# Attention in bursts of three, three and two scores with three gaps, items in a shared ring of banks, and a new order of loads and of GpSimd's work

### What is the reference?

```python
def _mha(x, ctx, mask, qw, qb, kw, kb, vw, vb):          # H = 16 heads of 16
    q = _split_heads(x @ qw + qb)
    k = _split_heads(ctx @ kw + kb)
    v = _split_heads(ctx @ vw + vb)
    scores = jnp.einsum('bqhd,bkhd->bhqk', q, k) / np.sqrt(D // H)
    if mask is not None:
        scores = scores + mask
    probs = jax.nn.softmax(scores, axis=-1)
    out = jnp.einsum('bhqk,bkhd->bqhd', probs, v)
    return out.reshape(x.shape[0], x.shape[1], D)

ca = _mha(input_tensor, ctx_tensor, ctx_attn_mask, ...)   # cross
x = _self_output(ca, input_tensor, ...)                   # product, residual, layer norm
sa = _mha(x, x, None, ...)                                # self
x = _self_output(sa, x, ...)
inter = gelu(x @ fi_w + fi_b); x = _self_output(inter, x, ...)
# then top-2 of 8 experts: silu(h @ w1) * (h @ w3) @ w2, added to h
```

### What does the change do?

The 64 scores of a unit go in eight blocks of eight: a burst of three scores and three maxima, a group of values, a burst of three and three, two items back to back, a burst of two and two, a group of values. Items and scores share a ring of four banks, handed out in the order of the program; the maxima keep three banks. Two maxima of each eight swap places, so that the row blocks still alternate. ScalarE and VectorE follow the same bursts; the moments of the norms and the gelu weights' conversions move to bursts. The load of x is issued three units ahead, at the end of a unit's loads; context and mask are loaded behind the parts of the queries and keys; GpSimd's last norm is cut in two, with the maxima's split between the halves.

```diff
-SCORE_BANKS, MAX_BANKS, MISC_BANKS = 3, 3, 1
+RING_BANKS, MAX_BANKS = 4, 3
+BLOCK_OF = ((0, 1, 2), (3, 4, 5), (6, 7))
+BLOCKS, BURSTS = H * QT // 8, 3 * H * QT // 8
...
-PERIOD_ITEMS = {0: [">k0"], 2: [">q0"], 4: ["<at3"], 6: ["<tb1"], 8: [">k1"], 10: ["<o0"],
-                12: ["<o1"], 14: [">q1"], 16: ["at0"], 18: [">v0"], 20: [">v1"], 22: ["at1"],
-                24: [">>in0"], 26: ["tb0"], 28: [">>in1"], 30: ["at2"]}
-X_MOMENTS = {7: 0, 8: 1, 9: 2, 10: 3, 11: 4}
-SUM_MOMENTS = {13: 0, 15: 1, 16: 2, 18: 3, 19: 4}
+BLOCK_ITEMS = ((">k0", ">q0"), ("<at3", ">k1"), ("<tb1", "at0"), ("<o0", "<o1"),
+               (">q1", ">v0"), ("at1", ">v1"), ("tb0", ">>in0"), ("at2", ">>in1"))
+X_MOMENTS = {1: (0,), 3: (1,), 4: (2,), 5: (3,), 7: (4,)}
+SUM_MOMENTS = {11: (0,), 12: (1, 2), 13: (3,), 14: (4,)}
...
-POOL_ITEMS = [">k0", ">q0", "<tb1", "max2", ">k1", ">>norm", "max3", ">q1", "<finish", ">max0",
-              ">>ctx0", ">>ctx1", ">>in0", "tb0", ">>in1", ">>resid", ">max1"]
+POOL_ITEMS = [">k0", ">q0", "max2", ">k1", "<tb1", "max3", ">>norm", ">resid", ">q1", "<scaled",
+              ">max0", "<shifted", "tb0", ">>in0", ">>ctx0", ">>ctx1", ">>in1", ">max1"]
...
+def places(units):
+    order = [(name.strip(">"), shifted(name, 0)) for name in START_ITEMS]
...
+        for block, items in enumerate(BLOCK_ITEMS):
+            for burst, scores in enumerate(BLOCK_OF):
+                order += [(8 * block + e, u) for e in scores]
+                if burst == 1:
+                    order += [(name.strip("<>"), shifted(name, u)) for name in items
+                              if present(name, before, after, after2)]
...
+        bank[key] = (n % RING_BANKS, None if first else order[n - RING_BANKS])
...
-    def max_place(m):
-
+    def max_place(n):
+
+        m = n ^ 1 if n % 8 in (4, 5) else n
         return m // 16, m // 8 % 2, m // 2 % 4, m % 2
...
             def period(u, par, now, before, after, after2):       # loads
...
-                if after2:
-                    if after2[0]:
-                        load_ctx(after2[1])
-                    load_x(u + 2, *after2)
                 if after:
-                    load_mask(u + 1, 1 - par, *after)
                     keep_parts(u + 1, 0, 0)
                     keep_parts(u + 1, 1, 0)
+                    load_mask(u + 1, 1 - par, *after)
                     load_stack(u + 1, 1 - par, 0, 0)
...
                 load_maxima(u, par, 2)
+                if after2 and after2[0]:
+                    load_ctx(after2[1])
...
                     store(u - 1, *before)
+                if u + 3 < len(units):
+                    load_x(u + 3, *units[u + 3])
...
             def period(u, par, now, before, after, after2):       # TensorE
-                for s in range(SLOTS):
-                    g, kt, i = s // 8, s // 2 % 4, s % 2
-                    if s % 8 == 0:
-                        pe.wait_ge(nm_in, 64 * (u * NG + g + 1))
-                    for half in range(2):
-                        score(u, 2 * s + half, par)
-                    for m in (2 * s + LEAD, 2 * s + LEAD + 1):
...
-                    for name, place, _ in banks[s]:
-                        item(...)
-                    if s % 2:
...
+                for block in range(BLOCKS):
+                    if block % 2 == 0:
+                        pe.wait_ge(nm_in, 64 * (u * NG + block // 2 + 1))
+                    (e0, m0), (e1, m1), (e2, m2) = of_burst(BLOCK_OF[0])
+                    score(u, e0, par)
+                    score(u, e1, par)
+                    highest(m0)
+                    highest(m1)
+                    score(u, e2, par)
+                    highest(m2)
+                    if block:
+                        values(u, (2 * block - 1) // QT, (2 * block - 1) % QT, par)
+                    elif before:
+                        values(u - 1, NG - 1, QT - 1, 1 - par)
+                    (e0, m0), (e1, m1), (e2, m2) = of_burst(BLOCK_OF[1])
+                    score(u, e0, par)
+                    highest(m0)
+                    score(u, e1, par)
+                    score(u, e2, par)
+                    highest(m1)
+                    highest(m2)
+                    for name in BLOCK_ITEMS[block]:
+                        if present(name, before, after, after2):
+                            item(name.strip("<>"), *whose(name, u, now, before, after, after2))
+                    (e0, m0), (e1, m1) = of_burst(BLOCK_OF[2])
+                    score(u, e0, par)
+                    score(u, e1, par)
+                    highest(m0)
+                    highest(m1)
+                    values(u, 2 * block // QT, 2 * block % QT, par)
```

More of the change, by code:

```diff
@@ L91, in present, with shifted @@
     return True
[L94 to L121, removed]
+def shifted(name, u):
+    return u + (2 if name.startswith(">>") else 1 if name.startswith(">") else
+                -1 if name.startswith("<") else 0)
+def places(units):
+    order = [(name.strip(">"), shifted(name, 0)) for name in START_ITEMS]
+    starting = len(order)
+    for u, now in enumerate(units):
+        before = units[u - 1] if u else None
+        after, after2 = (units[u + n] if u + n < len(units) else None for n in (1, 2))
+        for block, items in enumerate(BLOCK_ITEMS):
[4 more added lines that the diff above has]
+                              if present(name, before, after, after2)]
+    order += [(name, len(units) - 1) for name in END_ITEMS]
+    bank, stage, held = {}, {}, []
+    for n, key in enumerate(order):
+        first = n < RING_BANKS or starting <= n < starting + RING_BANKS
+        bank[key] = (n % RING_BANKS, None if first else order[n - RING_BANKS])
+        if isinstance(key[0], str) and kind_of(key[0]) in STAGED:
+            stage[key] = (len(held) % STAGES, held[-STAGES] if len(held) >= STAGES else None)
+            held.append(key)
+    return bank, stage
 def positive(count):
@@ L296, in whose, with max_bank @@
         return (u, *now)
[L298 to L309, removed]
-    def max_place(m):
+    def max_bank(u, n):
+        return MAXIMA + (u * 64 + n) % MAX_BANKS
+    def max_place(n):
+        m = n ^ 1 if n % 8 in (4, 5) else n
         return m // 16, m // 8 % 2, m // 2 % 4, m % 2
@@ L468, in start @@
                         load_ctx(1)
+                load_x(2, *units[2])
                 for g in range(2):
@@ L539, in split, with item @@
                     .then_inc(lo_made, 1)
-            def item(name, stage, u, cross, b):
+            def item(name, u, cross, b):
                 kind = kind_of(name)
+                stage = stage_of.get((name, u), (None,))[0]
                 n = int(name[-1]) if name[-1].isdigit() else 0
@@ L582, in item @@
                         .then_inc(res_made, 1)
-                elif kind == "finish":
-                    finish(pool, u, cross)
+                elif kind == "scaled":
+                    finish_scaled(pool, u, cross)
+                elif kind == "shifted":
+                    finish_shifted(pool, u, cross)
             def gelu_weights_low(n):
@@ L615, in start, with staged_frees @@
                 for name in ("in0", "in1", "k0", "q0", "k1", "q1"):
-                    item(name, places[name], 0, *now)
+                    item(name, 0, *now)
                 low_of_weights(range(3, 8))
                 pool.wait_ge(rows_folded, 2)
-                for name in ("resid", "max0", ">in0", ">in1", ">ctx0", ">ctx1", ">resid", "max1"):
+                for name in ("resid", "max0", ">in0", ">in1", ">ctx0", ">ctx1", "max1"):
                     if name[0] == ">":
-                        item(name.strip(">"), places.get(name), 1, *after)
+                        item(name.strip(">"), 1, *after)
                     else:
-                        item(name, places.get(name), 0, *now)
+                        item(name, 0, *now)
             def period(u, par, now, before, after, after2):
-                places = {name: stage for slot in period_banks(before, after, after2)
-                          for name, _, stage in slot}
                 for name in POOL_ITEMS:
                     if present(name, before, after, after2):
[L630 to L633, removed]
+                        item(name.strip("<>"), *whose(name, u, now, before, after, after2))
+                    if not after and name in ("max3", "<shifted"):
+                        gelu_weights_low(("max3", "<shifted").index(name))
             def end(u, now):
-                for name, _, stage in end_banks():
+                for name in END_ITEMS:
                     if kind_of(name) in STAGED:
-                        item(name, stage, u, *now)
-                A["last_finish"] = lambda eng: finish(eng, u, now[0])
+                        item(name, u, *now)
+                A["last_finish"] = lambda eng: (finish_scaled(eng, u, now[0]),
+                                                finish_shifted(eng, u, now[0]))
             run(pool, start, period, end)
```

(171 more changed lines are left out.)

21 lines of the change are left out of this document (10 added, 11 removed).

### What did one profiled run look like?

How to read it: one execution, slowest core, us unless ns; L and a number is a source line. 1 busy time by engine, 2 the same in 40 slices (tenths; PEclk the granted TensorE clock), 3 DMA queues, 4 the chain that set the end, 5 groups by cost and what they waited for, 6 DMA issues and landing times. The chain is left out here.

```text
span 1873.4 us, 35100 instructions
## 1 busy us (share of the span) xinstructions
PE 1739.5 (93%) x11784; PEld 1273.9 (68%) x11784; DVE 1441.6 (77%) x2810; ACT 1212.5 (65%) x2256; POOL 1165.6 (62%) x1062
## 2 busy tenths in 40 slices
PE   3999999999999999999998998956999999999996
PEld 2455555555555555555536888845999999999996
DVE  4888888788888888888853889886778877777873
ACT  2377777777677777777675454524677777777773
POOL 5457556574566754565444565655768778777776
PEclk8799999999999999999988999977999999999998
DMA  7645655456655566654524567565776777777672
GB/s 175 141 113 112 136 134 120 124 109 136 134 127 126 101 135 137 128 118 106 114 69 182 194 257 255 191 214 182 226 225 214 248 216 228 231 234 224 215 237 57
DMA packets 132904, 310.38 MB, mean 166 GB/s; under 512 B 16858, under 2 KB 55386, under 8 KB 132468
## 3 DMA queue, kind: packets, MB, share of 16 engines
q1 hardware_dynamic: 117844, 287.31, 54.2%
q0 software_dynamic: 13440, 17.93, 4.8%
q10 hardware_dynamic: 1440, 2.89, 0.6%
HBM read 198.46 MB, written 109.35 MB: 164 GB/s over the span
## 5 line engine op out<-in xcount | busy, mean ns | idle before, releaser
L819 DVE TENSOR_REDUCE nz<-ps 128x1 f32<-128x512 f32 x1024 | 650.3, 683 | 164.3 <-PE ps L1005 162.2
L754 ACT ACTIVATE spare<-ps 128x512 f32<-128x512 f32 x1024 | 571.5, 601 | 261.2 <-PE ps L1015 256.9
L2026 POOL TENSOR_TENSOR kq<-slices_f,kq 128x256 fp32r<-128x256 f32 x224 | 301.8, 1432 | 122.8 <-ACT kq L2084 121.5
L1015 PEld LDWEIGHTS ps<-kq 52*128 52x128 f32 x1024 | 102.1, 185 | 280.4 <-ACT spare L754 189.2
L1005 PE MATMUL ps<-kq 50*128 50x512 f32 x1024 | 263.0, 442 | 15.3 <-DMA kq<-parts_kept 10.2
L1027 PE MATMUL ps<-spare,vaug 128*32 128x512 f32 x2048 | 275.8, 611 | 0.0
L1015 PE MATMUL ps<-kq 52*128 52x512 f32 x1024 | 269.4, 502 | 5.6 <-ACT spare L754 4.0
L1005 PEld LDWEIGHTS ps<-kq 50*128 50x128 f32 x1024 | 194.9, 309 | 34.9 <-DVE nz L819 18.1
L1938 DVE TENSOR_TENSOR slices_f<-ps_f,slices_f 128x256 f32<-128x256 f32 x224 | 94.0, 420 | 120.8 <-ACT slices_f L2076 105.6
L2183 PE MATMUL ps_f<-kq 128*128 128x256 f32 x896 | 179.8, 284 | 5.9 <-DVE kq L1902 5.9
L2017 POOL DMA_INDIRECT out<-x_tok,targets x72 | 130.6, 1814 | 38.4 <-DMA out<-x_tok,targets 26.5
(11 more groups left out here) (258 smaller groups left out, 3948.0 us busy)
## 6 DMA issues: line engine op xcount, KB each, us to landing
we_raw<-in_experts_w SPq DMA_DIRECT2D x120, 896.0 KB, 5.0
kq<-parts_kept SPq DMA_DIRECT2D x384, 128.0 KB, 4.6
xs<-zeros SPq DMA_DIRECT2D x64, 518.0 KB, 7.6
parts_kept<-parts SPq DMA_DIRECT2D x64, 512.0 KB, 4.3
x_raw<-xs SPq DMA_DIRECT2D x32, 259.0 KB, 2.8
maxima<-nsplit SPq DMA_DIRECT2D x64, 128.0 KB, 3.5
x<-sum_tok SPq DMA_DIRECT2D x16, 512.0 KB, 2.7
x_tok<-x SPq DMA_DIRECT2D x16, 512.0 KB, 4.0
```

Of the source, the lines that this page charges most:

```text
L754: act.activation(probs[:, e % 8], ps[:, score_bank(e, par)], ACT.Exp, scale=SCALE).then_inc(exp_made, 1)
L819: dve.tensor_reduce(nz[:, g % 2, place:place + 1], ps[:, max_bank(m, par)], AX.X, ALU.max, negate=True).then_inc(max_made, 1)
L1015: pe.matmul(ps[:, score_bank(e, par)], kst[block, par, pair, kt * P:(kt + 1) * P], qst[block, par, pair, :], start=True, stop=True).then_i ...
L2026: pool.tensor_tensor(u_lo[:, it], u_f[:, pq % UPS], u_hi[:, it].bitcast(F32), ALU.subtract).then_inc(ulo_made, 1)
```

### How fast was the old version?

| what | before |
|---|---|
| time, median of 3 runs | 1875.56 us (1872.38 to 1880.92) |
| profiled execution, its own time | 1875.26 us |
| its span in the trace | 1873.4 us |
| TensorE, VectorE, ScalarE, GpSimd busy | 93%, 77%, 65%, 62% of the span |
| 1024 reductions of maxima (L819, VectorE) | 650.3 us, 683 ns each |
| 1024 exponentials (L754, ScalarE) | 571.5 us, 601 ns each |
| 1024 score matmuls (L1015, TensorE) | 269.4 us, 502 ns each |
| 1024 matmuls for maxima (L1005, TensorE) | 263.0 us, 442 ns each |
| one unit, from its second output transpose (573.71 us) to that of the next unit (631.21 us) | 57.5 us |

### What happened to the run time?

Change in run time: -1.8%.

The changed kernel takes 1842.89 us (median of four runs, 1841.68 to 1851.69) beside 1876.59 us of the kernel before (1872.38 to 1880.92): a ratio of 0.9823, with a 95% interval of 0.9804 to 0.9843. That is 33.7 us less; 1845 us was the forecast.

What follows compares the result with a forecast made beforehand. The prediction took TensorE to bound the attention's sixteen units of 57.5 us: 3 us saved per unit by fewer changes of matmul kind, about 1 us given back to VectorE, 32 us gained in all, so 1845 us, range 1822 to 1868.

Steps and rivals of the forecast that it cites:

- The prediction's mechanism: On TensorE in the attention, a change between a burst and a gap costs about 0.1 us on either side.
- 8 x 0.37 = 3 us per unit on TensorE: In attention, one burst and one gap fewer per eight scores save 0.35 to 0.4 us, 48 us in all.
- I give back about 1 us per unit: In attention, VectorE's little slack for the maxima's reductions takes back about 1 us per unit, leaving 16 x 2 = 32 us.
- the loads of x, context and mask, and GpSimd's order, are off the path: In the attention part these bring no gain or loss, as TensorE shows no long wait for a load.
- The rival, three maxima filling their banks and the shared ring holding up scores: In attention, 1.5 us more waiting per unit than is saved gives about 1900 us; slower was given 0.08.

### Why was the prediction right on the time and wrong in three of its terms?

- **The main cause is TensorE's fewer changes between bursts and gaps.** One of the sixteen units, where no load delays it, fell from 57.2 to 55.5 us; with VectorE's reductions cut to half of the columns, so that they hardly hold up TensorE, from 54.9 to 53.2. That is 1.7 us per unit on TensorE itself, about 25 us in fifteen intervals between units. Of the 1.7 us, 1.4 lie in the gaps, where two items now stand back to back (17.32 to 15.95 us per unit, with half of the columns), and 0.3 in the bursts of scores and maxima (21.64 to 21.31). With bursts of two put back, each item alone in its gap, and the rest of the change kept, the kernel took 1877.93 us, a ratio of 0.999 to before; two waits of TensorE that neither kernel has cost up to 17 us of that. The prediction's mechanism, that a run of one kind pays about 0.1 us more at its first and at its last matmul, holds: 0.33 to 0.34 us at the ends of a run against 0.23 inside it. The Trainium skill, "TensorEngine Tiling (Array Packing)", section "Key Properties", says that changing the tiling mode drains TensorE; the longer spacing at the ends of a run is in line with it.

- **The step "8 x 0.37 = 3 us per unit on TensorE" was too large; it measured 1.7 us.** It counted about 0.2 us for each burst and each gap that goes. The gaps brought nearly that, 1.4 us for eight per unit. The bursts did not: per eight scores they went from 4 x 0.67 = 2.68 us to 0.91 + 1.03 + 0.67 = 2.61, not to the 2.47 that the spacing promised. The second burst of three starts with a score and a maximum as a pair and ends 0.12 us later than the first, eight times per unit: 1 us. With half of the columns, three of the eight bursts of two also took 0.77 to 0.87 us.

- **The step "I give back about 1 us per unit" to VectorE was wrong.** TensorE's loss to the reductions, full against half, was 2.3 us per unit before and is 2.3 us after (57.2 less 54.9, 55.5 less 53.2). VectorE was near its limit, but the new placement spreads its backlog no worse; only some units, at 56.2 us, lose 0.7 more. The two wrong terms, 3 less 1 against 1.7 less 0, nearly cancel: 32 us forecast, some 25 measured from this cause.

- **The step "the loads of x, context and mask, and GpSimd's order, are off the path" was wrong.** The new loads alone, in the kernel before, gave 1871.11 us against 1880.48, 9 us; with only the loads put back in the changed kernel, the fifteen intervals add up to 846.2 us instead of 832.8. GpSimd's order bears on the path too: with bursts of two, the items in their old order and GpSimd's new one, TensorE waited 49.6 us in all for a part that GpSimd made too late, and the kernel took 1950.26 us. The list of TensorE's waits before hid the loads: it counts four waits of 4.3 us in all at the first maximum of the next unit, put down to "issue", but the four units in which they lie (at 212, 329, 445 and 676 us) were 1.0 to 3.2 us longer than the rest. A look at unit lengths over the whole attention, not at one unit and the list of waits, would have shown it.

- **The last interval was not in the sum at all.** It took 60.4 us before and 52.6 after, 6 us more than the regular saving. Before, GpSimd splits the last unit's first maxima only behind the whole norm, the first score waits for their load, and the clock then stands at its lower level, 1.2 GHz (0.50), from 937.4 to 951.0 us; half of these 13.6 us is 6.8 by estimate, about the whole excess. GpSimd's and TensorE's timelines, and the clock, before:

```profile
921.45 2.38 POOL L331 TENSOR_TENSOR sum_tok<-sum_tok,row_so_g 128x1024 f32<-128x1024 f32 x1
923.91 2.37 POOL L335 TENSOR_TENSOR sum_tok<-sum_tok,row_so_be 128x1024 f32<-128x1024 f32 x1
926.23 0.29 POOL L536 CAST nsplit<-nzt 128x128 fp32r<-128x128 f32 x1
```

```profile
935.18 0.50 PE L1015 MATMUL ps<-kq 52*128 52x512 f32 x2 [1.24 <-DMA kq<-maxima]
```

```profile
940.00:945.00 5.00, 5.00 (x19) 1.55 (x17) 2.61 (x5) 2.46 (x6) 0.00 (x0) 0.50 0.83 286
```

After, the split comes ahead of those two operations, and the same stretch keeps its clock:

```profile
896.19 0.30 POOL L531 CAST nsplit<-nzt 128x128 fp32r<-128x128 f32 x1
...
896.99 2.39 POOL L325 TENSOR_TENSOR sum_tok<-sum_tok,row_so_g 128x1024 f32<-128x1024 f32 x1
```

```profile
910.00:915.00 5.00, 5.00 (x36) 2.60 (x32) 3.95 (x8) 3.92 (x8) 0.00 (x0) 1.00 0.33 101
```

  GpSimd's order was not tried alone. With the bursts of two put back and the rest kept the interval took 55.1 us. With the new loads alone, in the kernel before, it took 60.6 us, but for another reason: the first score waited 0.39 us and the clock held; then ScalarE waited for the gelu layer's weights and TensorE for ScalarE, and the clock stood at 0.50 from 942.5 to 952.7 us. ScalarE's and TensorE's timelines with the new loads alone:

```profile
941.93 0.63 ACT L729 ACTIVATE kq<-vaug 128x512 fp32r<-128x512 f32 x1 [3.90 <-DMA vaug<-in_fi_w]
```

```profile
943.10 0.79 PE L1016 MATMUL ps<-kq 52*128 52x512 f32 x1 [2.97 <-ACT spare L755]
```

  So the trace shows GpSimd's new order at work, but how the 6 us divide between it, the order of items and the shared ring stays open.

- **The rival, three maxima filling their banks and the shared ring holding up scores, did not come about.** TensorE's waits in the changed kernel's attention name exponentials three times, 1.6 us in all, and with half of the columns left out of VectorE's reductions the bursts of three run at 0.91 and 1.03 us in the same ring of banks. A small wait of this sort fits the bursts of two behind two sets of transposes in that kernel: one has its second score at 746.06 us, just after the exponential four places back in the ring ends at 746.0. Such stretches make some 0.5 us per unit there and 0.1 us with full reductions.

The sum: about 25 us from the gaps and bursts, 7 us from the long units in the traces (9 in the times), some 6 us in the last interval, less a few from units at 56.2 and 57.0 us; 34 measured. The forecast of 1845 us was near in part by luck: a saving that was sized too large and a give-back that did not happen offset each other, and two gains that it had ruled out or left out filled the rest.

### What carries over to other kernels?

When matmuls of different array tilings alternate, count the changes of kind and price each by the spacing at the ends of a run against the spacing inside it, but measure bursts and gaps apart: here two items back to back brought 1.4 us per unit and the longer bursts 0.3. Look at the order inside the new run too: a burst that opens with a score and a maximum, and in which the row blocks do not strictly alternate, took back 1 us of the 1.7 us per unit that the spacing promised for the longer bursts. Lay out the length of every repetition of a loop before calling loads harmless; a wait of 2 us in one of four repetitions is invisible in a sum of busy time. And an order of items on one engine is half of a pair: with the same bursts, the items in an order that GpSimd does not follow cost some 72 us here (1950 against 1878, ratios of 1.034 and 0.999 to the kernel before).

### What did the runs show that was not expected?

Some short waits of TensorE were paid twice. In the kernel before, after a wait of 1.75 us for a load, the granted clock was 0.50 for some 3 us; after three shorter waits for the same kind of load, of 0.6 to 1.2 us, it stayed at 1.00. After another of 1.24 us, in which ScalarE and the loads also held back the matmuls that followed, it was 0.50 for 13.6 us. With the items in an order that GpSimd did not follow, the clock was a mean of 0.83 in the 10 us around a wait of 3.3 us, in units of 62 to 65 us. And a burst of three that opens with a score and a maximum was 0.12 us longer than one of the same six matmuls in another order. The delay arises at the opening maximum (0.62 us, where an opening score takes 0.50); whether the pair or the order of the row blocks makes it stays open.
